# Scattering whole token rows to the experts' lists in a perceiver block with top-2 expert routing

## The diff under test

The scatter no longer moves an 8-byte entry but the whole normalized row of 512 values with the row's number and its 8 weights behind it, 521 words, to the lists of all 8 experts; rows that an expert does not take go to spare places. The lists in device memory are filled with spare rows at first, one 512-row store for each of 16 sequences during the cross-attention. A job loads its rows by plain DMAs, and their numbers and weights by one more. The normalized rows have three buffers. The second bias leaves the tile loop: a job loads its expert's bias to all partitions, ACT scales it by the weight, and DVE adds the scaled product to it. The position arithmetic has three DVE steps where it had seven, and the router's matrix is no longer padded with zeros. Of expert 0's weights the loads 0 to 2 and the splits 0 to 3 stay in the loop's last two steps, splits 4 to 9 stand ahead of job 0, and 10 to 15 within it. `route` is adapted; it also writes the row's number and weights behind the row, and its step for a copy of the mask is gone.

```diff
+        SLOTS, ROW, META = E * T + 3 * E * P, D + 1 + E, 1 + E
+        lists = nc.dram_tensor("expert_rows", (SLOTS, ROW), F32).ap()
+        nx2 = [place(f"nx2{r}", kb, [P, ROW]) for r, kb in enumerate((o + 80, s0 + 12, o + 82.0625))]
+        meta = small("meta", [P, 2, CH, META])
+
+        def weight(q, c):
+            return meta[:, q % 2, c, 1 + q % E:2 + q % E]
+
+        def row_at(q, c):
+            return meta[:, q % 2, c, 0:1].bitcast(U32)
+
+        b2b = [place(f"b2b{r}", r0 + 2 * r, [P, D]) for r in range(2)]
...
-            for b in range(1, B):
-                fetch_ctx(b)
+            for b in range(B):
+                if b:
+                    fetch_ctx(b)
+                sp.dma_start(lists[b * WIDE:(b + 1) * WIDE, :], a["spare_rows"]).then_inc(spares_in, 16)
...
-                    sp.wait_ge(router_zero, 1)
-                    sp.dma_start(wrp[:, :, 0:E], a["Wr"].rearrange("(k p) e -> p k e", p=P)).then_inc(r_in, 16)
+                    for dst, name in ((before, "before"), (ones, "ones"), (slot_from, "slot_from"), (spare_slot, "spare_slot"), (row_of, "row_of")):
+                        sp.dma_start(dst[:], a[name]).then_inc(e_in, 16)
+                    sp.dma_start(wrp[:], a["Wr"].rearrange("(k p) e -> p k e", p=P)).then_inc(r_in, 16)
...
             for i in range(3):
                 fetch(w_load(0, i), w12[0, i])
-            for i in range(NT + 2):
-                if i == 1:
-                    sp.wait_ge(x1_done, NT)
-                    sp.wait_ge(c_psum, NT)
-                    sp.wait_ge(nxT_psum, NT)
-                    for dst, name in ((b2s, "b2"), (before, "before"), (ones, "ones"), (entry, "entry"), (slot_base, "slot_base"), (spare, "spare")):
-                        sp.dma_start(dst[:], a[name]).then_inc(e_in, 16)
-                if d_on(i, 3):
-                    store_seed(sp, i - 3)
-                for n in ahead(i)[0:2]:
-                    fetch(w_load(0, n + 3), w12[0, n + 3])
-                if d_on(i, 2):
-                    t = i - 2
-                    sp.wait_ge(e_norm, t + 1)
-                    sp.dma_start(x2n_dram[t * P:(t + 1) * P, :], nx2[:]).then_inc(x2n_stored, 16)
-                for n in ahead(i)[2:4]:
-                    fetch(w_load(0, n + 3), w12[0, n + 3])
+            for t in range(NT - 1):
+                store_seed(sp, t)
+            fetch(w_load(0, 3), w12[0, 3])
             store_seed(sp, NT - 1)
-            for i in range(11, NI):
+            for i in range(4, NI):
                 if i == 13:
                     sp.wait_ge(out_seeded, SEEDS)
+                    sp.wait_ge(e_norm, NT)
                 fetch(w_load(0, i), w12[0, i])
             for q in range(1, E):
                 for i in range(NI):
@@ -354,7 +335,7 @@
                         fetch(w_load(q, i), w12[q - E, i])
         def store_seed(sp, t):
-            sp.wait_ge(acc_done, t + 1)
+            sp.wait_ge(x2_done, t + 1)
...
             def turn_x2(t):
                 pe.wait_ge(e_norm, t + 1)
                 if t:
-                    pe.wait_ge(acc_done, t)
-                transposes(bank[7], [nx2[:, k * P:(k + 1) * P] for k in range(KD)]).then_inc(x2T_psum, 1)
+                    pe.wait_ge(slot_step, 3 * t)
+                transposes(bank[7], [nx2[t % 3][:, k * P:(k + 1) * P] for k in range(KD)]).then_inc(x2T_psum, 1)
...
-            def seed_turn(t):
-                pe.wait_ge(route_step, 9 * t + 9)
-                pe.wait_ge(slot_step, 7 * t + 1)
-                if t == NT - 1:
-                    pe.wait_ge(count_done, 2)
-                pe.transpose(bank[7][0:E, 0:P], entry_w[:, t, :, 1], ident[:]).then_inc(wT_psum, 1)
...
-            def seed(t):
-                pe.wait_ge(wT_done, t + 1)
-                pe.matmul(bank[7], wT[:], b2s[:], start=True, stop=True).then_inc(seed_psum, 1)
...
             def turn_rows(q, c):
-                if c == 0:
-                    pe.wait_ge(gathered, 16 * CH * (q + 1))
+                pe.wait_ge(rows_in[c], 16 * (q + 1))
                 if q or c:
                     pe.wait_ge(xgT_lo, CH * q + c)
                 else:
-                    pe.wait_ge(acc_done, NT)
+                    pe.wait_ge(count_done, 2)
+                    pe.wait_ge(slot_step, 3 * NT)
                 transposes(bank[7], [xg[c][:, k * P:(k + 1) * P] for k in range(KD)]).then_inc(xgT_psum, 1)
...
+                v.tensor_scalar(tail[:, 1:META], ex, sm[:, 2:3], None, ALU.mult).then_inc(route_step, 1)
...
+                place_of = rt[:, 4, :]
+                first, spare = 3 * t, float(t % 3 * E * P)
                 v.wait_ge(rank_psum, t + 1)
                 if t:
-                    v.wait_ge(slot_step, 7 * t)
-                v.tensor_copy(rank_i[:], bank[7][:, 256:256 + E]).then_inc(slot_step, 1)
-
-            def list_rows(t):
-
-                first = 7 * t
+                    v.wait_ge(slot_step, first)
+                v.scalar_tensor_tensor(place_of, bank[7][:, 256:256 + E], -spare, slot_from[:], ALU.add, ALU.add).then_inc(slot_step, 1)
+                v.wait_ge(slot_step, first + 1)
+                v.tensor_tensor(place_of, place_of, maskb[:, t, :], ALU.mult).then_inc(slot_step, 1)
+                v.wait_ge(slot_step, first + 2)
+                v.scalar_tensor_tensor(slot[:, t, :], place_of, spare, spare_slot[:], ALU.add, ALU.add).then_inc(slot_step, 1)
...
-            def take_seed(t):
-                v.wait_ge(seed_psum, t + 1)
-                v.tensor_tensor(x1[:, t, :], bank[7], x1[:, t, :], ALU.add).then_inc(acc_done, 1)
...
             def norm_x2(t):
                 ring = t % 2
                 v.wait_ge(x2_pow, t + 1)
-                if t:
-                    v.wait_ge(x2T_psum, t)
-                    v.wait_ge(x2n_stored, 16 * t)
-                v.tensor_scalar(nx2[:], x1[:, t, :], mv2[:, ring, 0:1], rstd2[:, ring, 0:1], ALU.subtract, ALU.mult).then_inc(e_norm, 1)
+                if t >= 3:
+                    v.wait_ge(x2T_psum, t - 2)
+                    v.wait_ge(rows_sent[t % 3], sent(t - 3))
+                v.tensor_scalar(nx2[t % 3][:, 0:D], x1[:, t, :], mv2[:, ring, 0:1], rstd2[:, ring, 0:1], ALU.subtract, ALU.mult).then_inc(e_norm, 1)
...
+            def weighted(q, width):
+                v.wait_ge(y_psum, NI * (q + 1))
+                done = CH * q
+                for c in range(width // P):
+                    done += chunk_share(width, c)
+                    v.wait_ge(ys_bias, done)
+                    v.scalar_tensor_tensor(ys[c][:], bank[3 + c], weight(q, c), ys[c][:], ALU.mult, ALU.add
+                                           ).then_inc(y_done, chunk_share(width, c))
...
+            for i in range(3, 8):
+                split_low(0, i)
+            for c in range(CH):
+                rows_low(0, c)
             split_low(0, 8)
             split_low(0, 9)
-            for c in range(CH):
-                rows_low(0, c)
-            for i in range(10, NI):
-                split_low(0, i)
...
+                if i == NT:
+                    for n in range(3):
+                        split_first(n)
+                if i == NT + 1:
+                    split_first(3)
...
-            def weighted(q, width, more):
-                e_, first = q % E, CH * (q // E)
-                s.wait_ge(listed[e_], LISTED + 16)
+            def weighted_bias(q, width, more):
+                s.wait_ge(meta_in[q % 2], 16 * (q // 2 + 1))
+                s.wait_ge(b2_in[q % 2], 16 * (q // 2 + 1))
                 if more:
                     s.wait_ge(xgT_psum, CH * (q + 2))
                 else:
                     s.wait_ge(scattered, q)
-                s.wait_ge(y_psum, NI * (q + 1))
                 for c in range(width // P):
-                    s.activation(ys[c][:], bank[3 + c], ACT.Copy, scale=tab_w[:, e_, first + c, 1:2]).then_inc(y_done, chunk_share(width, c))
+                    s.activation(ys[c][:], b2b[q % 2][:], ACT.Copy, scale=weight(q, c)).then_inc(ys_bias, chunk_share(width, c))
...
+            def send_row(t, e_, sent_on):
+                g.indirect_dma_start(lists, bass.IndirectOffsetOnAxis(slot[:, t, e_:e_ + 1], 0), nx2[t % 3][:], None).then_inc(sent_on, 16)
+            def send_rows(t):
+                g.wait_ge(slot_step, 3 * t + 3)
+                    g.wait_ge(spares_in, 16 * B)
+                for e_ in range(E):
+                    send_row(t, e_, rows_sent[t % 3])
...
-            def get_list(e_):
-                g.wait_ge(listed[e_], LISTED)
-                g.dma_start(tab[:, e_, :, :].rearrange("p c two -> p (c two)"),
-                            table[T * e_:T * (e_ + 1), :].rearrange("(p c) two -> p (c two)", p=P)).then_inc(listed[e_], 16)
-            def gather(q):
+            def fetch_rows(q):
                 e_, first = q % E, CH * (q // E)
-                g.wait_ge(listed[e_], LISTED + 16)
+                at = e_ * T + first * P
                 if q == 0:
```

(147 more changed lines are left out.)

115 lines of the change are left out of this document (23 added, 92 removed).

## The computation

```python
x = x + xattn(layernorm(x), ctx)     # 16 heads of 64, a layernorm behind its residual
x = x + attn(layernorm(x))           # 16 heads of 32, rotary positions, 64 tokens a sequence
x = x + ffn(layernorm(x))

def ffn(xf, W1, b1, W2, b2, Wr, br):  # 8 experts, hidden size 2048
    logits = xf @ Wr + br
    topv, _ = lax.top_k(logits, 2)
    masked = where(logits >= topv[:, 1:2], logits, -inf)
    weights = softmax(masked)
    h = gelu(einsum('td,edh->eth', xf, W1) + b1[:, None, :])
    expert_out = einsum('eth,ehd->etd', h, W2) + b2[:, None, :]
    return einsum('etd,te->td', expert_out, weights)
```

## Baseline

| | before |
|---|---|
| median of 3 runs | 1933.16 us (1929.07 to 1939.35) |
| the profiled execution: own time, span | 1941.56 us, 1939.8 us |
| PE busy | 1721.7 us, 89% |
| DVE busy | 850.9 us, 44% |
| ACT busy | 691.3 us, 36% |
| POOL busy | 327.1 us, 17% |
| DMA | 44838 packets, 126.82 MB |

### Its profile

The page is one execution under the profiler, slowest core; times in us unless marked ns, Lnnn a source line. Parts: engine busy times, 40 slices in busy tenths (PEclk is TensorE's granted clock), DMA queues, the critical chain, the costliest instruction groups (busy, mean ns, idle before and its releaser), DMA issues.

```text
span 1939.8 us, 26917 instructions
## 1 busy us (share of the span) xinstructions
PE 1721.7 (89%) x10858; PEld 1433.0 (74%) x10858; DVE 850.9 (44%) x1568; ACT 691.3 (36%) x1328; POOL 327.1 (17%) x239
## 2 busy tenths in 40 slices
PE   6999999999999999999986788740498998998996
PEld 5788888888888888888865666530498888887885
DVE  4243433433344333443348664531355545445641
ACT  5233333333333333333244342330234334334521
POOL 3100000000000000000037224434202102102100
PEclk9999999999999999999988899875699999998998
DMA  6200000000000000000023023336336536536621
GB/s 210 77 16 7 23 22 23 23 22 1 22 23 22 23 22 23 1 22 23 1 93 109 27 23 34 28 61 89 119 120 181 152 99 185 151 99 165 202 51 19
DMA packets 44838, 126.82 MB, mean 65 GB/s; under 512 B 8280, under 2 KB 8792, under 8 KB 44656
## 3 DMA queue, kind: packets, MB, share of 16 engines
q1 hardware_dynamic: 36640, 110.29, 20.5%
q0 software_dynamic: 8032, 14.29, 3.8%
HBM read 113.49 MB, written 12.19 MB: 65 GB/s over the span
## 4 chain that ended last, share of the span: by engine, by line
PE 80%; POOL 4%; DMA 4%; DVE 4%; issue 3%; ACT 2%; another core or an unknown queue 1%; SPq 0%; ACTq 0%; DVEq 0%; POOLq 0%
PE psum L368 59%; PE psum L689 12%; PE psum L373 5%; PE psum L463 3%; DMA raw<-in_W 1%; DVE ya L840 1%; POOL route_table L1460 1%; ACT P L1272 1%; POOL rstd L1409 1%; POOL x L1438 1%; POOL ya L1437 1%; DMA xg<-x2n_rows,tab 1%; DMA xr<-in_x 1%; POOL Wh L1405 0%
## 5 line engine op out<-in xcount | busy, mean ns | idle before, releaser
L368 PE MATMUL psum<-ctx,Wk 128*128 128x512 f32 x1536 | 384.9, 399 | 0.0
L368 PE MATMUL psum<-Wv,ctx 128*128 128x512 f32 x1536 | 369.1, 389 | 1.7 <-DVE V L789 0.9
L368 PEld LDWEIGHTS psum<-Wv,ctx 128*128 128x128 f32 x1536 | 288.2, 188 | 62.2 <-DVE V L789 1.3
L368 PEld LDWEIGHTS psum<-ctx,Wk 128*128 128x128 f32 x1536 | 279.2, 188 | 55.5
L368 PE MATMUL psum<-xgT,Wh 128*128 128x256 f32 (+2 forms) x1536 | 276.6, 333 | 35.0 <-issue 35.0
L368 PEld LDWEIGHTS psum<-xgT,Wh 128*128 128x128 f32 x1536 | 246.1, 197 | 57.1 <-issue 37.5
L799 DVE SCALAR_TENSOR_TENSOR kT<-psum,bkc,kT 128x512 fp32r<-128x512 f32 x128 | 96.1, 750 | 434.3 <-ACT kT L1163 434.3
L689 PE MATMUL psum<-Wh,hs 128*128 128x512 f32 x1056 | 260.9, 392 | 3.2 <-DVE hs L1062 3.2
L689 PEld LDWEIGHTS psum<-Wh,hs 128*128 128x128 f32 x1056 | 194.6, 189 | 40.1 <-DVE hs L1062 3.4
L1405 POOL TENSOR_TENSOR ctx<-raw,ctx 128x1024 fp32r<-128x1024 f32 x32 | 76.1, 2395 | 763.0 <-ACT ctx L1098 763.0
L1163 ACT ACTIVATE kT<-psum,bkc 128x512 fp32r<-128x512 f32 x128 | 88.3, 690 | 254.1 <-PE psum L368 254.1
(11 more groups left out here) (153 smaller groups left out, 1767.1 us busy)
## 6 DMA issues: line engine op xcount, KB each, us to landing
raw<-in_W SPq DMA_DIRECT2D x128, 512.0 KB, 3.7
raw<-in_ctxT SPq DMA_DIRECT2D x32, 512.0 KB, 3.7
out_x<-x SPq DMA_DIRECT2D x12, 256.0 KB
xs<-in_x SPq DMA_DIRECT2D x4, 512.0 KB, 7.2
raw<-in_Wq SPq DMA_DIRECT2D x4, 512.0 KB, 5.1
raw<-in_Wv SPq DMA_DIRECT2D x4, 512.0 KB, 3.8
raw<-in_Wk SPq DMA_DIRECT2D x4, 512.0 KB, 3.8
raw<-in_Wo SPq DMA_DIRECT2D x4, 512.0 KB, 3.7
```

Source lines behind the costliest of these rows:

```text
L368: mm = pe.matmul(dst, l, r, start=n == 0, stop=n == len(pairs) - 1)
```

## Expected

It took TensorE to bound the attention and the expert jobs, and waits the hand-over between them. Savings of 58 us less 8 lost gave 50, plus about 6 for TensorE's clock: 1933 - 56 = 1877 us, range 1848 to 1908.

## On the chip

The kernel now needs 5.3% less time.

The changed kernel takes 1831.57 us (median of 4 runs, 1827.01 to 1833.09) against 1931.78 us before (4 runs): ratio 0.9471, 95% interval 0.9439 to 0.9503, or 100 us less. The predicted 1877 us and its range down to 1848 lie above it.

What follows compares the result with a forecast made beforehand.

Steps and rivals of the forecast that it cites:

- fewer steps and waits per tile: Tile loop: the change leaves each tile fewer steps and waits, 8 us saved in all.
- weight loads that no longer stand in the routing chain: Before the last list positions: weight loads 0 to 2 leave the routing chain, about 10 us saved; load 3 stays.
- the two weight waits: Routing chain before the change: waits for weight loads, 13.88 us ahead of the last positions and 14.27 us behind them.
- The seed chain: Between last positions and products: seed products behind a late weight split, removed as part of the 35 us saved there.
- The hand-over to the jobs: From last list positions to steady expert products: near 39 us instead of 74.5, so 35 us saved.
- the load of the router's matrix: SyncE queue: the router-weight load that held it until 1017.79 us waits no longer, 5 us saved.
- contention: Row scatters to all eight experts: 64 of 267 KB, 17 MB in all, charged as 5 us lost.
- 3 for the jobs: Expert jobs: job 0 starts with fewer weights ready and each job loads the second bias, 3 us lost.
- A tile's scatters: DMA engines: a tile's 1024 packets at 147 ns cost about 9.4 us, less than a tile lasts.
- The rival's time of 1945 us: Row packets cost twice as much; tiles, weight and instruction loads wait, 10 us in each tile and job 0; slower 0.05.
- the half rate of TensorE: TensorE's half rate ends sooner after the change, about 6 us more saved.

## Review

### Why the prediction was wrong

The forecast was 1877 us, 56 less than before; 1831.57 were measured, 100 less. The largest single cause of the gain that the runs isolate was not in the prediction at all. **The scattered list entries lay too close together in device memory, and while they were written, everything else that used the DMA engines crawled.** With every instruction of the kernel before kept and only the places of the 8-byte entries moved 2048 bytes apart, it took 1878.27 us against 1921.74, a ratio of 0.9767: 43 us. Leaving the scatters of seven of the eight tiles out gave 0.9758, the same within the intervals. The row scatter of the change has no such crowding, as its places are 2084 bytes apart.

- **The step that failed: the tile loop, with 8 us for fewer steps and waits per tile and 10 for weight loads that no longer stand in the routing chain.** Those 18 us stood for what the traces show as 66.8: 56.6 between the router sums of tiles 0 and 6 (the first step that a tile takes in the routing) and 10.2 more to tile 7. A large part was crowding: tiles 0 to 6 took 159.0 us before and 124.0 with the entries apart, though the trace with 159.0 is of a long execution. In the slow stretches stood waits for an unknown queue of about 6 us each, and two waits for weights of 13.88 and 14.27 us; with the entries apart, the chain of waits has 3.49 and 3.99 for weights and none for an unknown queue. The prediction took the two weight waits for a matter of order on ScalarE, and passed over the waits for an unknown queue.
- **The seed chain was priced by its own few steps.** This chain, which adds the weighted second biases to the row, coupled TensorE, ScalarE and VectorE in program order: TensorE could not begin the next tile's projection before VectorE had taken the maxima of this one and read the ranks. With the scatters left out, leaving the seed chain out as well moved the ratio from 0.9758 to 0.9628: 25 us (15 to 35 by the intervals), 3 us a tile. Taken out alone it gave 0.9911, 16 us; whether the crowding hid a part of it is not shown, as the intervals meet. Without the scatters and the seed chain, tiles 0 to 6 took 104.4 us, and the whole change has 102.4.
- **The hand-over to the jobs: the right number, in part by luck.** From the last positions to steady products 39 us were forecast in place of 74.5, and 39.4 were measured. The prediction put the 35 us down to the list reload, the indirect gathers and the seed chain, with its weight wait. Yet with all of these kept and only the entries apart the stretch took 54.2 us, and without the scatters of seven tiles and the seed chain, but with reload and gathers, 43.1. So most of the 35 was crowding and seed chain. To all the rest, reload and gathers among it, 3.7 us are left, or 8.6 if the stretch is counted from the router sum of tile 7.
- **Right in kind: the load of the router's matrix.** It was issued at 1006.41 instead of 1017.79 us; 5 us were forecast, and tile 0's router sum came 3.5 earlier. In the other kernels without this change it came 1.4 to 3.7 later than with it.
- **Costs that did not come.** 5 us were charged for contention and 3 for the jobs. The changed kernel with 8 bytes a row, places apart, took 1827.52 us and its tiles 0 to 6 the same 102.4, so the 17 MB of rows cost nothing that shows, and the eight jobs took 547.8 us against 551.8. A tile's scatters were to take 9.4 us of the 16 engines, as 1024 packets of 147 ns. Between 1140 and 1240 us of the changed kernel the software queue and the scatters that fed it show as

```profile
q0 software_dynamic: 3743, 12.47, 32.1%
...
expert_rows<-nx,slot POOLq DMA_INDIRECT x47, 3.4
```

  That is 0.321 x 100 us / 47 x 8 = 5.5 us a tile. The price of a packet was near, 0.321 x 16 x 100 us / 3743 = 137 ns, but that is a mean of long and tiny packets, and a tile has about 640 packets, not 1024. The rival's time of 1945 us rested on packets twice as dear.
- **Not isolated: the half rate of TensorE.** 6 us were forecast from a clock that recovers sooner. The mean granted clock rose from 0.941 to 0.960, and between the router sums of tiles 0 and 7 TensorE was busy 102.5 us instead of 129.8, at a granted clock of 0.92 instead of 0.85. How much of this shortened the kernel beyond the waits no run separates.

What is left after the scatters and the seed chain, 0.9628 to 0.9471 or 30 us, was not isolated by a run of its own. Between the trace of the kernel without scatters and seed chain and that of the changed one 4.7 us lie between the router sums of the last two tiles, 4.9 before the last positions, where weight splits stood among the position steps, 3.7 in the hand-over, 7.5 in the jobs, and 3.4 in the rest, 24.1 us in all of the profiled executions.

The Trainium skill, "DMA: Bandwidth & Descriptors", section "Specifications", gives 512 bytes as the smallest transfer at line rate, with a read-modify-write below. By size alone 8-byte entries should cost alike wherever they lie, and the runs do not bear that out. In the changed kernel, adjacent entries took 1836.40 us; with the same entries 2048 bytes apart it took 1827.52 us and its tile loop 102.4 us, as with rows of 2084 bytes, so in this case the measured spacing decides.

One thing stays open: what crowding costs depends on the kernel around it, and the 43 us are not a fixed share of the 100. In the kernel before crowding cost 43 us; in the changed kernel the same count of 8-byte scatters to adjacent places cost 8.9 us against places apart (1836.40 and 1827.52). The layout of the routed entries differs (64 bytes apart before, 8 bytes here; the spare ones, three of four, lie 8 bytes apart in both), and so do the order of the steps and what else is loaded at that time. No run separates these. Nor does any run show what in the memory or the engines makes close writes slow.

### What to carry to other kernels

Compare the DMA share with the GB/s of the same stretch: a share near full at 15 GB/s is a fault to be found, not traffic, and the transfer that is named there may be the victim, so remove the store and the small scatter each by itself. Try small scattered writes further apart in device memory before you make them rarer or larger. Do not take a mean time per packet, or a count of packets, from one kind of transfer to another. When a forecast number comes true, ask whether its terms did: here the hand-over met its 39 us with other terms. Before you price a small chain by its own durations, ask what stands behind each of its steps in the program order of every engine.

### What the runs showed of the hardware

- In this case small writes next to each other slowed the other DMA queues of the core. Two tiles' stores, 864 packets with 1.57 MB on the hardware queue, took 44.1% of the 16 engines with crowded 8-byte scatters beside them, and 10.7% with those 2048 bytes apart. The software queue, which carries the scatters, shows at 2.9% and 1.1%: most of the cost is booked on the other queues.
- The slow stretch reaches the queue of instruction loads. Between 1140 and 1270 us its 16 KB packets took 2.5 us on average in the kernel before, and 1.2 us with the places apart. Waits for a remote source or an unknown queue stood in the tile loop of all five kernels with crowded scatters throughout it, the longest of each between 6.7 and 11.5 us, and in none of those with places apart, with whole rows or without the scatters. That these were waits for instructions is likely, but not shown.
- 64 scatters of whole rows, 17 MB in all, fitted beside the tile loop, each landing 3.4 us (median) after its issue: at a DMA share of 0.41 and 154 GB/s between 1140 and 1240 us the tiles kept 17.2 us. The kernel before had a share of 0.38 at 33 GB/s in the same stretch.
